# Routing image 0 inside the causal attention of image 1, and spreading the experts' opening over their blocks

**Profile.** One profiled execution on the slowest core, in us unless ns is written; L12 is line 12 of the kernel. 1 busy time (PEld: TensorE's weight loads), 2 busy tenths in 40 slices (PEclk: granted clock), 3 DMA queues, 4 the chain that ended last, 5 costly groups with the idle time before them and its releaser, 6 DMA issues. The chain is left out here.

```text
span 2225.8 us, 29697 instructions
## 1 busy us (share of the span) xinstructions
PE 2043.5 (92%) x10740; PEld 1177.0 (53%) x10740; DVE 1564.4 (70%) x2049; ACT 1392.2 (63%) x2121; POOL 470.9 (21%) x523
## 2 busy tenths in 40 slices
PE   6799999999999996789999999999999998589998
PEld 2578888778888884333333323323233333555655
DVE  5687777767777776788778778776676642676665
ACT  5567777677777774346566666777767775334443
POOL 3541121200000003312233110000000000067776
PEclk9799999999999997689999999999999999599999
DMA  4000000000000000100000000000000000468774
GB/s 88 1 1 1 1 1 1 1 1 1 1 1 1 1 1 24 26 12 12 15 19 8 12 15 1 8 1 8 8 1 8 8 15 1 103 141 203 175 166 97
DMA packets 40690, 66.10 MB, mean 30 GB/s; under 512 B 17091, under 2 KB 28003, under 8 KB 40547
## 3 DMA queue, kind: packets, MB, share of 16 engines
q1 hardware_dynamic: 39827, 64.09, 12.5%
q10 hardware_dynamic: 720, 0.13, 0.0%
HBM read 52.10 MB, written 2.36 MB: 24 GB/s over the span
## 5 line engine op out<-in xcount | busy, mean ns | idle before, releaser
L1509 DVE TENSOR_REDUCE ca.peaks<-ca.pM 128x2 f32<-128x1024 f32 (+3 forms) x576 | 628.0, 1132 | 252.4 <-PE ca.pM L1237 134.8
L1405 ACT ACTIVATE ca.probs<-ca.pS 128x512 f32<-128x512 f32 (+3 forms) x1152 | 591.5, 559 | 273.2 <-PE ca.pS L1256 198.1
L1256 PE MATMUL ca.pS<-ca.QT,ca.KT 99*128 99x512 bf16 (+3 forms) x1152 | 422.2, 372 | 34.6 <-ACT ca.probs L1405 30.6
L1237 PE MATMUL ca.pM<-ca.KT,ca.QT 96*128 96x512 bf16 (+3 forms) x1152 | 382.8, 373 | 30.1 <-DVE ca.peaks L1509 23.6
L650 ACT ACTIVATE ga.attn<-ga.pS 128x1024 f32<-128x1024 f32 x256 | 262.9, 1027 | 186.6 <-PE ga.pS L550 140.5
L773 DVE TENSOR_TENSOR ga.attn_lo<-ga.attn,ga.attn_hi 128x1024 fp32r<-128x1024 f32 x256 | 322.7, 1260 | 26.0 <-DVE ga.attn_hi L767 1.4
L1256 PEld LDWEIGHTS ca.pS<-ca.QT,ca.KT 99*128 99x128 bf16 x1152 | 110.5, 98 | 344.0 <-ACT ca.probs L1405 308.9
L1276 PE MATMUL ca.pO<-ca.probs,ca.VA 128*32 128x512 f32 (+3 forms) x2304 | 288.4, 573 | 0.0
L652 ACT ACTIVATE ga.attn<-ga.attn 128x1024 f32<-128x1024 f32 x256 | 271.6, 1061 | 8.1
L767 DVE CAST ga.attn_hi<-ga.attn 128x1024 fp32r<-128x1024 f32 x256 | 189.1, 739 | 78.2 <-ACT ga.attn L652 74.3
L563 PE MATMUL ga.pO<-ga.attn_hi,ga.Vhi 128*128 128x512 f32 x512 | 204.3, 399 | 5.6 <-DVE ga.attn_hi L767 5.6
(11 more groups left out here) (263 smaller groups left out, 2558.1 us busy)
## 6 DMA issues: line engine op xcount, KB each, us to landing
ex.wb<-wd SPq DMA_DIRECT2D x48, 320.0 KB, 10.1
ex.wb<-wd SPq DMA_DIRECT2D x24, 512.0 KB, 9.1
ex.wb<-wd SPq DMA_DIRECT2D x16, 448.0 KB
ex.wb<-wd SPq DMA_DIRECT2D x40, 128.0 KB
tok.x<-x SPq DMA_DIRECT2D x16, 256.0 KB, 9.2
ca.QT<-ca.QP SPq DMA_DIRECT2D x32, 96.0 KB, 2.3
ca.QT<-ca.QP SPq DMA_DIRECT2D x32, 64.0 KB, 2.1
out<-all.H SPq DMA_DIRECT2D x8, 256.0 KB, 2.7
```

Of the source, the lines that this page charges most:

```text
L1237: last = pe.matmul(pM[:, h, 0:keys], QT[0:STACK, n % 3, h, t * P:(t + 1) * P], KT[0:STACK, b, h // 2, c * CH:c * CH + keys], start=True, s ...
L1256: last = pe.matmul(pS[:, h % 2, q0:CH], KT[:, b, h // 2, (c * CT + t) * P:(c * CT + t + 1) * P], QT[:, n % 3, h, q0:CH], start=True, stop= ...
L1405: act.activation(probs[:, e % 2, hh, q0:CH], pS[:, hh % 2, q0:CH], ACT.Exp, scale=float(HD) ** -0.5).then_inc(probs_made, 1)
L1509: dve.tensor_reduce(peaks[:, t, 2 * k:2 * k + 2, c:c + 1].rearrange("p h c -> p (h c)"), pM[:, 2 * k:2 * k + 2, 0:keys], AX.X, ALU.max).th ...
```

**Old kernel.**

| what | value |
|---|---|
| median of 3 runs | 2225.78 us |
| the profiled execution: its own time, its span | 2227.87 us, 2225.8 us |
| PE (TensorE matmul) busy | 2043.5 us, 92% |
| DVE (VectorE) busy | 1564.4 us, 70% |
| ACT (ScalarE) busy | 1392.2 us, 63% |
| POOL (GpSimd) busy | 470.9 us, 21% |
| PE busy in 15 us stretches from 1890, 1905 and 1920 us | 6.84, 8.80, 5.16 us |
| granted TensorE clock in those three | 0.50 of full |

**Computes.**

```python
h = _rmsnorm(x, ln1_w)                     # x: (2, 4096, 64)
q, k, v = h @ wq.T, h @ wk.T, h @ wv.T     # 4 query heads, 2 key/value heads of 16
...                                        # rotary embedding, causal scores
att = softmax(scores)
x = x + (att @ v) @ wo.T
flat = _rmsnorm(x, ln2_w).reshape(-1, 64)
probs = softmax(flat @ router_w.T)         # 8 experts
tp, ti = top_k(probs, 2)
weights = one_hot(ti) * tp / (sum(tp) + 1e-09)
for e in range(8):                         # 170 hidden columns each, 1360 in all
    out += weights[:, e:e+1] * ((silu(flat @ w1[e].T) * (flat @ w3[e].T)) @ w2[e].T)
return x + out
```

**Patch.** Image 0's rows are scaled, split, turned and routed in block 8 of the attention (the longest one of image 1), and ranked in block 9. Its routing weights go to DRAM from there. The experts load `w1`, `w3`, `w2` and `wb` at once, turn chunks 0 and 1 and begin their steps. The other 14 chunks are turned, and image 1 routed, between the steps, through the one bank `pT`. At the attention's opening, the scaling of the rows by `inv_std` and the filling of `VA` move from VectorE to GpSimd, chunk by chunk, and VectorE waits for fewer transfers.

```diff
@@ causal_weights
+                    "rraw": [P, NE], "ln2": [P, 1], "limit": [P, NE]},
                    [(name, half, d[source]) for half in (0, C)
-                    for name, source in (("wraw", "wqkv"), ("woraw", "wo"), ("ln1", "ln1_w"))] +
-                   [("cos", None, d["cos"]), ("sin", None, d["sin"])])
+                    for name, source in (("wraw", "wqkv"), ("ln1", "ln1_w"))],
+                   [("cos", None, d["cos"]), ("sin", None, d["sin"])] + [("woraw", half, d["wo"]) for half in (0, C)] +
...
@@ normed_input
-            chain.then(dve.tensor_tensor(XC[:, 0:SCALED, :], XC[:, 0:SCALED, :], bcast(inv[:, 0:SCALED], 2, C), ALU.mult))
             dve.wait_ge(root_made, 2)
-            chain.then(dve.reciprocal(scale[:], root[:]))
+            chain.then(dve.reciprocal(ms[:], root[:]))
+            chain.ready()
+            chain.then(dve.tensor_tensor(scale[:], ms[:], inv[:], ALU.mult))
@@ causal_jobs
+    wide, next_wide = jobs[CHUNKS], jobs[CHUNKS + 1]
+    wide[8].append(("mean_square", 0))
+    wide[9].append(("root", 0))
+    wide[10] += [("inverse", 0), ("router", 0)]
+    for c in range(CHUNKS):
+        wide[12 + 2 * c].append(("split", 2 * CHUNKS + c))
+        wide[14 + 2 * c].append(("rows", 2 * CHUNKS + c))
+        wide[15 + 2 * c].append(("route", c))
+    for u, kind in ((4, "margin"), (5, "exponentials"), (6, "probabilities"), (8, "compare"), (9, "compare"), (10, "count"),
+                    (11, "count"), (12, "count"), (14, "choose"), (15, "choose"), (17, "weights")):
+        next_wide[u].append((kind, sum(other == kind for unit in next_wide for other, *_ in unit)))
@@ causal_attention, tensor
+            def route(c):
+                turn_free(("route", c))
+                wait_taken(pe, TURN["rows", 2 * CHUNKS + c])
+                pe.wait_ge(router_made, 1)
+                for t in range(CT):
+                    last = pe.matmul(pX[:, t * 2 * NE:(t + 1) * 2 * NE], xT[:, c % 2, t * P:(t + 1) * P], rboth[:],
+                                     start=True, stop=True)
+                last.then_inc(turn_ready, 1)
@@ causal_attention, gpsimd
             def split(p):
...
+                if FIRST <= p < 2 * CHUNKS:
+                    scaled(p)
+                    chain.ready()
+                    chain.then(pool.memset(VA[:, tiles, :, :], 0.0))
+                    chain.ready()
+                    chain.then(pool.memset(VA[:, tiles, :, HD:HD + 1], 1.0))
+                    chain.ready()
+                    pool.sem_inc(fills_done, 1)
+
+            def scaled(p):
+                b, c, tiles = chunk_of(p)
+                pool.wait_ge(hx_made, p + 1)
+                pool.tensor_tensor(X2[:, tiles, :], X2[:, tiles, :], bcast(inv_std[:, tiles], 2, C),
+                                   ALU.mult).then_inc(rows_scaled, 1)
@@ causal_attention, vector
-            def prepare_rest():
-                split_weights(dve, chain, woraw[:], wohi[:], wolo[:])
-                dve.tensor_tensor(X2[:, SCALED:TILES, :], X2[:, SCALED:TILES, :],
-                                  bcast(inv_std[:, SCALED:TILES], 2, C), ALU.mult).then_inc(rest_scaled, 1)
-                chain.then(dve.memset(VA[:, FIRST * CT:TILES, :, :], 0.0))
...
+            def margin():
+                wait_taken(dve, TURN["route", CHUNKS - 1])
+                chain.then(dve.tensor_tensor(logits[:], both[:, :, 0, :], both[:, :, 1, :], ALU.add))
...
@@ expert_turns
+    for n in range(2, BATCH * CHUNKS):
+        turns[2 * n - 2].append(("rows", n))
+        if n >= CHUNKS:
+            turns[2 * n - 1].append(("route", n))
+    turns[RANK_AT[-1] + 2].append(("weights", 1))
@@ experts, sync
+            for top_half in (0, C):
+                sp.dma_start(ln2[top_half:top_half + C, :], d["ln2_w"]).then_inc(w1_in, 16)
+                sp.dma_start(raw1[top_half:top_half + C, :], d["w1"]).then_inc(w1_in, 16)
+            for top_half in (0, C):
+                sp.dma_start(raw3[top_half:top_half + C, :], d["w3"]).then_inc(w3_in, 16)
+            for k in range(4):
+                spread(0, k)
+            sp.dma_start(w2[:], d["w2"]).then_inc(w2_in, 16)
+            for k in range(4, HM):
+                spread(0, k)
@@ experts, tensor
-            turn(0)
-            turn(1)
-            pe.wait_ge(router_made, 1)
-            for n in range(2, CHUNKS + 2):
...
-            pe.wait_ge(wlo_made, 2)
+            turn_rows(0)
+            turn_rows(1)
...
             for g in range(END):
                 if g < ALL:
                     project(g)
...
+                for kind, n in TURNED_AT[g]:
+                    if kind == "rows":
+                        turn_rows(n)
+                    elif kind == "route":
+                        route(n)
+                    elif kind == "weights":
+                        turn_weights()
+                    else:
+                        turn_y(n)
@@ experts, vector, in the loop over steps
+                if g == 1:
+                    sum_down()
+                elif g == 8:
+                    router()
+                if g % 2 == 0 and g // 2 + 2 < N:
+                    split(g // 2 + 2)
```

More of the change, by code:

```diff
@@ L133, in load @@
             eng.dma_start(target[:] if half is None else target[half:half + C, :], source).then_inc(self.arrived, 16)
+        for name, half, source in self.later:
+            target = self.by_name[name]
+            eng.dma_start(target[:] if half is None else target[half:half + C, :], source).then_inc(self.later_arrived, 16)
 def gated_weights(nc, ctx, d):
@@ L934, in causal_jobs @@
     jobs[0][1] += [("project", 3), ("rope", 3)]
-    jobs[0][2] += [("split", 4)]
+    jobs[0][2] += [("split", 4)] + [("scaled", p) for p in range(FIRST)]
     jobs[0][3] += [("keys", 3), ("stack", 3)]
@@ L984, in causal_plan @@
     return plan
-FIRST = 3
-SCALED = FIRST * CT
-TURNED = ("rows", "out", "y", "wo", "project", "keys", "query", "shift")
+TURNED = ("rows", "out", "y", "wo", "project", "keys", "query", "shift", "route", "weights")
 def turned_by_dve(job):
-    return job[0] in ("out", "y", "wo") or job[0] == "rows" and not 0 < job[1] < FIRST
+    return job[0] in ("out", "y", "wo") or job[0] == "rows" and not 0 < job[1] < FIRST and job[1] < 2 * CHUNKS
 def turned_in_output(job):
@@ L1009, in causal_attention @@
     TAKEN = [sum(turned_by_dve(other) == turned_by_dve(job) for other in TURNS[:i + 1]) for i, job in enumerate(TURNS)]
+    SCALED_AT = {p: i + 1 for i, p in enumerate(args[0] for _, _, jobs in PLAN for kind, *args in jobs
+                                                if kind == "scaled" or kind == "split" and FIRST <= args[0] < 2 * CHUNKS)}
     LASTN = len(BLOCKS) - 1
@@ L1122, in rope @@
             wait_taken(eng, TURN["project", p])
+            if p < 2:
+                eng.wait_ge(weights.later_arrived, weights.later_count)
             if p:
@@ L1200, in turn_shift, with turn_weights @@
                                         shift[:, t].rearrange("p h k -> p (h k)"), identb[:])
+                last.then_inc(turn_ready, 1)
[6 more added lines that the diff above has]
+                                     start=True, stop=True)
+                last.then_inc(turn_ready, 1)
+            def turn_weights():
+                turn_free(("weights", 0))
+                pe.wait_ge(weights_turnable, 1)
+                for g in range(TG):
+                    last = pe.transpose(pX[:, g * P:(g + 1) * P], turned_weights[:, g].rearrange("p e t -> p (e t)"), ident[:])
                 last.then_inc(turn_ready, 1)
@@ L1342, in place_shift, with store_weights @@
                                  SP[h * SHIFT:(h + 1) * SHIFT, n % 2, :]).then_inc(shifts_in[n % 2], 16)
+            def store_weights():
+                wait_taken(sp, TURN["weights", 0])
+                for e in range(NE):
+                    sp.dma_start(weights.routed[e, 0:SEQ].rearrange("(g t p) -> t g p", t=16, p=P),
+                                 wT[e * 16:(e + 1) * 16, :, :]).then_inc(routed_stored, 16)
             sp.wait_ge(ones_made, 1)
@@ L1354, in _ @@
                         place_shift(*args)
+                    elif kind == "weights":
+                        store_weights()
+            sp.wait_ge(routed_stored, 16 * NE)
         @block.scalar
@@ L1433, in _ @@
                         take_shift(*args)
+                    elif kind == "root":
+                        roots()
+                    elif kind == "route":
+                        take_route(*args)
+                    elif kind == "exponentials":
+                        exponentials()
+                    elif kind == "weights":
+                        take_weights()
         @block.gpsimd
@@ L1464, in _ @@
                         split(*args)
+                    elif kind == "scaled":
+                        scaled(*args)
                     elif kind == "rope" and args[0]:
@@ L1620, in routing_rows, with expert_turns @@
     return out
+def expert_turns(last):
```

(120 more changed lines are left out.)

344 lines of the change are left out of this document (224 added, 120 removed).

**After the run.** The kernel now needs 0.85% more time.

The changed kernel takes 2248.23 us, the median of 7 runs (2240.42 to 2250.17), against 2226.09 us of the kernel before beside it: a ratio of 1.0085, 95% interval 1.007 to 1.01. It is slower, by 19 us at the middle of the ratio: a small change, but clear of the noise. The profiled execution took 2247.04 us (span 2245.2 us).

What follows compares the result with a forecast made beforehand. The prediction took TensorE to bound the attention of image 1 and the experts' steps. 2225.8 - 23 (experts) + 13 (attention) - 5 (its opening) = 2211 us, likeliest 2209 us as work may hide in TensorE's waits; range 2197 to 2219 us.

Steps and rivals of the forecast that it cites:

- 23 us had been forecast: Experts' stage: 38 us saved at its opening, less 11 us of turns and routes and about 4 us of waits and clock.
- the prediction's sum (2211 us): Whole kernel: 2225.8 - 23 (experts) + 13 (attention) - 5 (attention's opening) = 2211 us; likeliest time put at 2209 us.
- The first expert matmul comes 38 us earlier in its stage: Experts' opening: first matmul needs only w1, its split and two turned chunks; steps start near 1906.5 instead of 1944.19 us.
- The 1.41 us allowed for the high half: Experts' opening: ScalarE's time for the high half of w1, before the steps start near 1906.5 us.
- What moves costs TensorE 11 us, and about 4 us more for waits and clock: Experts' steps: 14 turns and 8 routes cost 11 us; waits on bank pT and half clock at the start about 4 us.
- a GpSimd product of 4.44 us beside VectorE's scaling: Attention's opening: the product took 4.44 us while VectorE scaled rows, 0.99 us later; part of the 6 us saving claimed there.
- Routing and ranking cost the attention 13 us: Attention of image 1: 8 turns and 8 routes add 8 us to TensorE; 5 of the ranking's 12 us on VectorE reach it.
- The attention's opening gains 5 us: Attention's opening: slow GpSimd product and earlier wait on weights gone, 6 us saved; about 1 us lost on GpSimd's new work.
- The opposite case named in the prediction: Experts and attention: ranking, routing and single-bank turns stall TensorE at every hand-over, giving back 40 us and more, 2232 us; slower 0.05.

**Why the prediction was wrong.**

It forecast 2209 us, 17 us less; the kernel became 19 us slower, on the other side. The main cause is in the experts' steps: the 14 turns put between them made TensorE wait for rows that VectorE split late, 16.4 us in all. The steps grew by 33.9 us where 15 us had been allowed, which ate nearly all of the 37.5 us gained at the stage's opening. Taking the two hindrances of VectorE away together (splits left out, router's transfers first) made the experts' stage 17.1 us shorter and the kernel 2229.9 us. The stage is then 20.7 us shorter than before, where 23 us had been forecast. What cancels it is the attention: 14.4 us in the two blocks with routing and ranking, and in that execution 6.0 us in a block that ran in part at half clock.

Of the 34 us between the prediction's sum (2211 us) and the profiled execution (2245.2 us), 19.4 lie in the experts' stage, 6.7 in the attention's blocks 10 to 15, 4.3 in its opening, and the rest, about 4, in small differences elsewhere.

- **"The first expert matmul comes 38 us earlier in its stage": right.** It came 9.8 instead of 47.3 us after the stage's start, 37.5 us, by the path that was named: `w1` loaded, cut into its two halves, then the first step. The 1.41 us allowed for the high half are ScalarE's at 1915.99 us in the trace before, and not in the rows that the prediction names.
- **"What moves costs TensorE 11 us, and about 4 us more for waits and clock": the first part right, the second is the step that failed.** With both hindrances away and the clock in the steps as before (0.98 on average), TensorE is busy 10.3 us longer than before in its steps, for 14 turns and 8 routes. In the changed kernel about 23.6 us come on top of that instead of 4: 19.6 us in which TensorE is not busy, 16.4 us of waits for split rows among the new ones, and 4.0 us of busy time at a lower clock. The prediction counted turns and routes as TensorE's work and never costed what VectorE must do ahead of each turn, nor asked where that stands in VectorE's order.
- **The first hindrance, order.** VectorE runs in program order: a split waits behind the preparation of `w2`, for whose transfer VectorE stood still for 2.30 us, and behind that of `router`. Its last transfer was used at 1957.43 us, 19 us after its issue at 1938.36 us, with the transfer engines full (a DMA share of 1.04). TensorE's longest single wait, 6.35 us, is this one. With the router's transfers ahead of the broadcasts VectorE's wait on them is gone, yet the stage shortens by 3.0 us only.
- **The second hindrance, durations.** The split was 1.1 us while GpSimd was idle, and up to 2.9 us beside GpSimd's products. With GpSimd's product cut to 64 columns 13 of 14 casts were back at 0.29 or 0.30 us, and the late waits for split rows fell from 4.8 to 0.4 us. In 6 of the 14 stretches of 5 us between 1930 and 2000 us VectorE was busy 4.8 or 4.9 us; between 2050 and 2100 us it is 3.4 of 5. The Trainium skill says this of the hardware (SBUF — State Buffer, "Who interferes with whom"): VectorE's second port pair is GpSimd's only one, copies and casts can take it in a fast mode, and the later instruction of the two waits until the first is done. The traces agree: all 7 casts of 1.25 us or more ended 0.15 us after GpSimd's product. A sign of it stood in what the prediction itself used, a GpSimd product of 4.44 us beside VectorE's scaling; it was applied to the attention's opening and not to the steps.
- **Why the two edits gave more together.** Read from one profiled execution each, the stage became 5.9 and 3.0 us shorter with one edit and 17.1 us with both. The same stage without an edit took 325.3, 326.9 and 326.9 us, so the surplus is more than that noise. Each hindrance does stand in for the other in places: with the splits gone TensorE arrived sooner at the late transfer and waited 9.77 us in one piece. But the time in which TensorE was not busy in the steps fell by 8.0, 4.3 and 13.2 us, nearly a sum. Most of the surplus is busy time: 276.0 us in the changed kernel, 277.9 and 277.1 us with one edit, 272.0 us with both, at a mean granted clock of 0.97, 0.95, 0.96 and 0.98. Against a second execution of the changed kernel (36.7 us not busy, 279.3 us busy) about half of the surplus is busy time. The medians of the whole kernel show no surplus: 9 to 12 and 8 to 11 us alone, 15 to 18 us together.
- **"Routing and ranking cost the attention 13 us": right in the sum, which is luck, and wrong in the parts.** It was 14.4 us. Eight turns and routes were put at 8 us and the ranking at 5 us; the block with the turns and routes grew by 12.1 us and the one with the ranking by 2.3 us. Within the first, 2.1 us were a thing not thought of: the root in the middle of exponentials makes ScalarE load two function tables of 1.28 us each, and with a copy in its place the block took 106.6 instead of 108.7 us. By the Trainium skill (ScalarE: Activation LUTs, "What ACT_TABLE_LOAD costs") a switch of table set costs 1283 ns for the load and about 2.66 us with its drain; two switches would make an estimated 5.3 us. The trace agrees with the load and not with the total: the instruction behind each load starts within 0.01 us of its end, and the two loads and the root took ScalarE 2.9 us, from 1483.02 to 1485.88 us.
- **"The attention's opening gains 5 us": wrong, it gained 0.7 us.** Block 0 did shorten by 3.8 us, and the GpSimd product named took 0.99 instead of 4.44 us. But the same change issues 13 transfers instead of 8 in the small stage ahead, the stage ends only when they are issued, and the attention started 3.1 us later behind its predecessor; with five of them issued inside the attention 2.9 us of that came back.
- **The opposite case named in the prediction** had stalls at every hand-over giving back 40 us and more in both bounded stages, 2232 us (40 us alone would make about 2223 us). The size was not far off: the steps and blocks 1 to 15 grew by 56.5 us. But it came on VectorE's side and not through the one bank: with both hindrances out of the way TensorE waited 5.6 us in all between the second and the 34th step, and never longer than 1.71 us. A chance of 0.05 for slower was far too small for a plan that adds work of three engines to a loop where every buffer hand-over is in order.
- **Left open.** In the changed kernel's first profile TensorE's clock was at half in block 14 of the attention (30.0 instead of 24.0 us), with no wait over 0.7 us in the 15 us before it; the same attention code took 30.0 us in one more execution and 25.3 to 25.6 us in four. It was not tried what brings it on, nor what brings on the half clock in the steps. It is part of why the medians of the changed kernel, 2248.2 and 2245.2 us, lie 5 to 8 us above its best profiled execution, 2240.5 us. Nor was it tried whether a kernel that keeps its splits can be freed of both hindrances.

**What to carry to other kernels.**

When work is moved from an idle opening into a loop that one engine bounds, cost it on every engine that takes part, in that engine's order: one producer that waits on a late transfer, or shares its port with a neighbour, stops the bounding engine in order. Issue small transfers that an in-order engine needs ahead of the bulk ones, and count the issues that a stage's end waits for. Try suspected causes together as well as alone, and read the clock and the whole kernel's medians beside the stage: here 5.9 and 3.0 us of the stage became 17.1 us, and the surplus came more from the clock than from the waits.

**What the runs showed of the hardware.**

- A VectorE cast of 128x256 takes 0.29 us beside an idle GpSimd and up to 1.27 us beside a GpSimd product; all 7 casts of 1.25 us or more in the changed kernel ended 0.15 us after that product. With GpSimd's product cut to 64 columns and `hidden` cleared first, the cast beside a clearing of 3.51 us took 3.13 us and also ended 0.15 us after it.
- A VectorE product of two 128x256 tiles, 0.42 us with GpSimd idle, took 0.91 to 1.51 us in 7 of the 14 splits between the steps.
- ScalarE went on within 0.01 us of the end of a 1.28 us table load.
- SyncE issues one of the short stage's transfers every 0.63 us; moving five of them out of that stage brought TensorE's first turn 2.9 us nearer.
- The granted clock fell to 0.5 (1.2 GHz) inside a stage where TensorE was busy, and not in every execution. Stretches of the changed kernel, in the same columns as above (TensorE's busy time is the first, the clock the third from the end):

```profile
1865.00:1870.00 5.00, 4.35 (x38) 1.78 (x36) 3.44 (x8) 3.49 (x9) 0.00 (x0) 1.00 0.00 0
1870.00:1875.00 5.00, 4.37 (x17) 1.15 (x16) 0.41 (x2) 2.50 (x6) 0.00 (x0) 0.66 0.00 0
1875.00:1880.00 5.00, 3.20 (x21) 1.31 (x21) 1.69 (x4) 3.37 (x7) 0.00 (x0) 1.00 0.00 1
1880.00:1885.00 5.00, 4.90 (x21) 2.40 (x21) 0.42 (x1) 1.43 (x4) 0.17 (x1) 0.59 0.01 2
1885.00:1890.00 5.00, 4.57 (x19) 1.01 (x18) 0.42 (x1) 2.81 (x6) 0.45 (x1) 0.50 0.01 3
```

TensorE was busy 3.2 of 5 us before the longer fall, and from 1895 us on the clock was at 1.00 again.
